# A diffusion block's head rebuilt: weights turned by VectorE, mixing tiles from a 0/1 table, loads and splits re-ordered

## Chip, cores and metric

One NeuronCore of one Trainium2 chip (trn2) runs the kernel. The metric is device microseconds of one execution; the time of a kernel is the median of its runs.

## What is computed

64 sequences of 32 rows and 512 columns (`x`), each with a condition vector of 128. Everything is float32. Cut to what matters:

```python
# condition: one 32x32 mixing matrix and one bias per sequence
h = gelu(cond @ W0 + b0); h = gelu(h @ W1 + b1)
att = softmax(h @ W2 + b2)                         # 64 x 8
agg_w = einsum('bk,koi->boi', att, weight)         # 64 x 32 x 32
agg_b = att @ bias_k                               # 64 x 32
hs = einsum('boi,bih->boh', agg_w, x) + agg_b[:, :, None]
# feed-forward on the 2048 rows of hs
top2 = sum of the two largest of hs @ gate_w       # 8 columns
shared = relu(hs @ up_w) ** 2 @ down_w             # 512 -> 1024 -> 512
routed = ((hs @ fc1_w @ expert_w) * top2) @ fc2_w  # 512 -> 256 -> 256 -> 512
out = x + layernorm(shared + routed) * gamma + beta
```

## The kernel before

**Tiling.** Four sequences of 32 rows fill the 128 partitions; such a tile is one of 16, and four tiles make a block of 512 tokens (`TB = 4`, `TOK = 512`, `NBLK = 4`). The mixing of a tile is a product with a block-diagonal matrix `mix[:, t, :]` of 128x128: four 32x32 blocks on the diagonal (one per sequence, from `agg`), zeros elsewhere. The result, `h`, lies transposed: HID in four chunks (c = 0 to 3) on the partitions, tokens along the free axis.

**Precision.** The large products run in float32 of reduced precision (`f32r`); each operand is split in a high part (rounded, `_hi`) and a low part (the difference, `_lo`), and a product is three: hi by hi, hi by lo, lo by hi (`three_products`, L932 to L934). ScalarE makes the high parts, VectorE the low ones.

**Stages of a block** on TensorE: up layer (eight column pieces m of 128, over four chunks c), latent product (two), gate product (L998), the mixing of the next block (L906), and the down layer with the routed part. Blocks 1 and 2 are a loop; block 0 and block 3 are written out. Each engine's order is the order in which its statements stand; semaphores tie the engines.

**The head** (until the first up product at 15.3 us) is what the change touches:

- SyncE's queue loads, in this order: `mlp_sb` (condition and W0), `b2_rows` (the bias of the logits, 8 values broadcast to 64 partitions), `experts_sb` in three pieces, `x_cur` in two, `up_w` in five pieces into `up_raw` (a view of `late`). After a wait for `rows_copied` come the store of the bias rows, `latents_sb`, `affine_sb`, and after the store `agg_b` for the later blocks; then `down_w`, once all of `up_w` is split. ScalarE's queue loads the kernels' weights (`weight_raw`), the rest of the two layers' weights (`mlp_sb`, W1, W2, b0, b1) and `bias_sb`.
- TensorE makes H1, H2 and the logits (L866, L875, L881), between them `WEIGHT_T` (L878): the product of a padded, turned weight tile with a table `repeat` of four unit matrices, which puts the turned weights on all four groups of 32 partitions. `fold_expert` (L859) multiplies the experts' matrix into fc2 once for all.
- VectorE turns the weights (L585), adds the logits' bias (L590), takes the maximum (L592); ScalarE makes the exponential (L449). VectorE copies `WEIGHT_T` out of PSUM (L602). TensorE spreads the attention over the partitions (`ATT_P`, L889). VectorE multiplies weights and attention (L608) and sums over the eight kernels (L612), in two pairs of tiles: this is `agg`.
- The mixing tiles of block 0 are copied from `agg` into `mix`, which GpSimd has zeroed (L372): three groups of the first pair and two of the second by ScalarE (L486), one by GpSimd (L389), two by VectorE (L668).
- GpSimd multiplies attention and the kernels' bias (`att_bias`, L380), ScalarE rounds it (L479), GpSimd subtracts (L394); TensorE's bias product (`FIRST_BIAS`, L923) puts the result on all partitions, behind three chunks of the first mixing (L912). ScalarE copies it to `agg_b` (L497), behind the rounding of the first piece of `up_w` (L461).
- VectorE: `first_mix_bias` (L636) adds the bias to a mixed chunk, `first_mix_low` (L640) makes its low part; ScalarE's `first_mix_high` (L474) the high part. `split_up` (L619) makes the low parts of `up_w`, piece 0 ahead of the first bias add, piece 1 behind it, the others at the end.
- In block 0 TensorE takes column pieces 0 and 1 together (`up_first_block`), six products for each chunk: L950, L952, L950, L952, then L956 twice; from piece 2 on L932 to L934.

In every later block GpSimd fills `mix` anew (`next_mix`, L405) by four copies of 32 partitions each, made of sums that VectorE has computed meanwhile.

## Time and profile before

| | |
|---|---|
| median of three runs | 256.69 us (256.10, 256.69, 256.84) |
| span of the profiled execution, first to last instruction | 254.6 us |
| TensorE busy | 248.0 us (97%), 1291 products |
| VectorE, ScalarE, GpSimd busy | 155.8, 81.8, 39.4 us |
| granted TensorE clock, mean | 0.995 |
| DMA | 15.60 MB; the 16 engines 60 to 90% busy in the first four of 40 slices |

The profile is of one execution. Its times count from the first instruction; the execution's own time is not given apart from the three runs, so its span is read beside their median, 2.1 us above it. PE is TensorE, PEld its weight loads, DVE is VectorE, ACT ScalarE, POOL GpSimd, SP SyncE; a q behind the name is the engine's queue, where it issues DMAs. A matmul of float32 goes in two passes, each with a row of its own; one of f32r in one.

### The profile page before, as it was taken

Reading aid. Unit: us, or ns where it says so; the run is one execution under the profiler, and the core shown is the slowest. Engines: PE = TensorE matmul, PEld = TensorE weight load, DVE = VectorE, ACT = ScalarE, POOL = GpSimd, SP = SyncE. Lnnn points to the kernel's source line nnn. Section 1 sums busy time; section 2 is a strip of 40 time slices with the busy share of each in tenths; the row PEclk is TensorE's granted clock in tenths of the full one; section 3 lists DMA queues with packets and bytes.
Section 4 is the critical chain, followed back from the end, with each engine's and each line's share of the span. In section 5 each row is a group of like instructions: output and inputs, shape, how many; then the busy total and the mean of one; then the engine's idle time right before and its main releaser. Section 6 shows DMA issues by size and latency. Waiting matters only on the chain.

```text
span 254.6 us, 3526 instructions
## 1 busy us (share of the span) xinstructions
PE 248.0 (97%) x1291; PEld 207.1 (81%) x1291; DVE 155.8 (61%) x272; ACT 81.8 (32%) x142; POOL 39.4 (15%) x45
## 2 busy tenths in 40 slices
PE   8999999999999999999999999999999999999992
PEld 7877887988888888888888888888888888788891
DVE  4798999944448964644447983464444953406453
ACT  4669856411003452321112534331111355202100
POOL 2400021000117120001114411001111700001110
PEclk9999999999999999999999999999999999999997
DMA  6994804001111400001111220000011100000111
GB/s 161 332 324 153 305 17 153 0 0 44 41 41 41 167 0 0 3 0 42 41 41 41 78 87 0 0 0 11 31 41 44 42 0 0 0 3 8 74 44 41
DMA packets 10444, 15.60 MB, mean 61 GB/s; under 512 B 1088, under 2 KB 4928, under 8 KB 10432
## 3 DMA queue, kind: packets, MB, share of 16 engines
q1 hardware_dynamic: 9984, 15.33, 17.6%
q8 instruction: 8, 0.13, 0.2%
q10 hardware_dynamic: 448, 0.11, 0.2%
q14 instruction: 4, 0.03, 0.0%
HBM read 11.23 MB, written 4.20 MB: 61 GB/s over the span
## 4 chain that ended last, share of the span: by engine, by line
PE 89%; DMA 3%; issue 2%; DVE 1%; SPq 1%; ACT 0%; POOL 0%; POOLq 0%; DVEq 0%
PE ps L932 27%; PE ps L934 27%; PE ps L933 27%; PE ps L906 4%; DMA late<-in_up_w_dram 3%; PE ps L998 2%; PE ps L950 1%; PE ps L956 1%; PE ps L952 1%; SPq L322 0%; POOL rstd L417 0%; DVE stats L714 0%; DVE y_buf L712 0%; DVE h_full L636 0%; ACT h_hi L474 0%
## 5 line engine op out<-in xcount | busy, mean ns | idle before, releaser
L932 PE MATMUL ps<-down_hi,sq_hi 128*128 128x512 f32 (+1 forms) x136 | 51.2, 377 | 0.0
L933 PE MATMUL ps<-down_lo,sq_hi 128*128 128x512 f32 (+1 forms) x136 | 51.2, 377 | 0.0
L934 PE MATMUL ps<-down_hi,sq_lo 128*128 128x512 f32 (+1 forms) x136 | 51.2, 376 | 0.0
L932 PE MATMUL ps<-h_hi,up_hi 128*128 128x512 f32 x120 | 46.8, 390 | 0.0
L934 PE MATMUL ps<-h_hi,up_lo 128*128 128x512 f32 x120 | 46.7, 389 | 0.0
L933 PE MATMUL ps<-h_lo,up_hi 128*128 128x512 f32 x120 | 46.7, 389 | 0.0
L417 POOL TENSOR_TENSOR rstd<-mv,half 128x1 f32<-128x1 f32 x16 | 15.3, 954 | 158.2 <-DVE mv L719 153.2
L512 ACT ACTIVATE relu_sq<-ps 128x512 f32<-128x512 f32 x32 | 19.1, 597 | 57.7 <-PE ps L934 44.3
L712 DVE TENSOR_TENSOR y_buf<-ps,y_buf 128x512 f32<-128x512 f32 x15 | 10.4, 692 | 41.0 <-PE ps L934 40.7
L685 DVE CAST sq_hi<-relu_sq 128x512 fp32r<-128x512 f32 x32 | 22.6, 706 | 16.2 <-ACT relu_sq L514 15.7
L932 PEld LDWEIGHTS ps<-down_hi,sq_hi 128*128 128x128 f32 x136 | 25.6, 188 | 4.7
L933 PEld LDWEIGHTS ps<-down_lo,sq_hi 128*128 128x128 f32 x136 | 25.6, 188 | 4.7
L934 PEld LDWEIGHTS ps<-down_hi,sq_lo 128*128 128x128 f32 x136 | 25.6, 188 | 4.7
L529 ACT ACTIVATE y_buf<-ps,top 128x512 f32<-128x512 f32 x15 | 10.2, 687 | 56.7 <-PE ps L934 56.7
L687 DVE TENSOR_TENSOR sq_lo<-relu_sq,sq_hi 128x512 fp32r<-128x512 f32 x32 | 26.5, 828 | 1.1
L932 PEld LDWEIGHTS ps<-h_hi,up_hi 128*128 128x128 f32 x120 | 22.5, 188 | 5.0 <-DVE up_lo L619 0.4
L934 PEld LDWEIGHTS ps<-h_hi,up_lo 128*128 128x128 f32 x120 | 22.5, 188 | 4.7
L933 PEld LDWEIGHTS ps<-h_lo,up_hi 128*128 128x128 f32 x120 | 22.5, 188 | 4.6
L514 ACT ACTIVATE relu_sq<-relu_sq 128x512 f32<-128x512 f32 x32 | 20.2, 632 | 1.0
L727 DVE SCALAR_TENSOR_TENSOR late<-y_buf,rstd,late 128x512 f32<-128x512 f32 x15 | 11.3, 752 | 7.6 <-POOL rstd L417 5.6
L410 POOL TENSOR_TENSOR late<-x_cur,affine_sb 128x2048 f32<-128x2048 f32 x3 | 14.2, 4750 | 2.8 <-DVE late L727 2.8
L932 PE MATMUL ps<-q_hi,lat_hi 128*128 128x512 f32 (+1 forms) x34 | 13.3, 390 | 0.0
(137 smaller groups left out, 308.7 us busy)
## 6 DMA issues: line engine op xcount, KB each, us to landing
out_dram<-late SPq DMA_DIRECT2D x15, 256.0 KB, 2.0
x_cur<-in_x_dram SPq DMA_DIRECT2D x3, 1024.0 KB, 5.2
late<-in_down_w_dram SPq DMA_DIRECT2D x4, 512.0 KB, 5.3
late<-in_up_w_dram SPq DMA_DIRECT2D x3, 512.0 KB, 8.8
x_cur<-in_x_dram SPq DMA_DIRECT2D x2, 512.0 KB, 7.2
experts_sb<-in_experts_dram SPq DMA_DIRECT2D x3, 256.0 KB, 3.5
agg_b<-aggb_dram SPq DMA_DIRECT2D x1, 768.0 KB, 4.9
latents_sb<-in_latents_dram SPq DMA_DIRECT2D x1, 528.0 KB, 4.8
```

The costliest lines, as they stand in the source:

```text
L410: nc.gpsimd.tensor_tensor(x_beta, x_cur[:, :, :], beta_b.unsqueeze(1).to_broadcast([P, TB, HID]), ALU.add).then_inc(xbeta_ready, 1)
L417: nc.gpsimd.tensor_tensor(rstd[:, :], mv[:, 1:2], half[:, :], ALU.pow).then_inc(rstd_done, 1)
L512: nc.scalar.activation(relu_sq[:, m % 2, :], ps[:, UP_BANK[m], :], ACT.Relu).then_inc(relu_done, 1)
L514: nc.scalar.activation(relu_sq[:, m % 2, :], relu_sq[:, m % 2, :], ACT.Square).then_inc(square_done, 1)
L529: nc.scalar.mul(y_buf[:, t % 2, :], routed(t), top2[:, t:t + 1]).then_inc(scaled_done, 1)
L685: nc.vector.tensor_copy(sq_hi[:, m, :], relu_sq[:, m % 2, :]).then_inc(sq_hi_ready, 1)
L687: nc.vector.tensor_tensor(sq_lo[:, m, :], relu_sq[:, m % 2, :], sq_hi[:, m, :].bitcast(fp32), ALU.subtract).then_inc(sq_lo_ready, 1)
L712: nc.vector.tensor_tensor(y, shared(t), y, ALU.add).then_inc(y_done, 1)
L727: nc.vector.scalar_tensor_tensor(out=out_buf[:, t, :], in0=y, scalar=rstd[:, :], in1=x_beta[:, t, :], op0=ALU.mult, op1=ALU.add).then_inc( ...
L932: nc.tensor.matmul(dst, a_hi, b_hi, start=first, stop=False)
L933: nc.tensor.matmul(dst, a_hi, b_lo, start=False, stop=False)
L934: return nc.tensor.matmul(dst, a_lo, b_hi, start=False, stop=last)
```

## The change

- The bias of the logits no longer comes as a broadcast load and a VectorE add: it is a second product into the same PSUM range, a row of ones by `bias_sb`'s last eight columns. Maximum and exponential read PSUM.
- The load of both layers' weights moves from ScalarE's queue to the second place of SyncE's. The load of the latents goes ahead of the wait for `rows_copied`.
- VectorE turns the weights four times, once for each group of 32 partitions; the table, the product and the PSUM copy go. GpSimd reorders them (`weight_T`).
- A table `own_seq` of 128x4 zeros and ones says which sequence of a tile a partition belongs to. The mixing tiles are the product of `agg` and this table, both broadcast: for block 0 two VectorE operations (a pair of tiles each), for later blocks one GpSimd operation in the place of four copies. The zeroing of `mix` goes.
- ScalarE copies the bias rows earlier and rounds the third piece of `up_w` between the second and third chunk. The low part of piece 1 of `up_w` is made by GpSimd. TensorE takes, for each chunk of the first block, both products with `up_hi` first, then both with `up_lo`, then both with `h_lo`.

```diff
             sp.dma_start(mlp_sb[:, 0:NB + D], mlp[:, 0:NB + D]).then_inc(mlp_loaded[0], 16)
-            sp.dma_start(b2_rows[:, :], kernels[0, C * C + C:C * C + C + K].partition_broadcast(NB)
-                         ).then_inc(b2_loaded, 16)
+            sp.dma_start(mlp_sb[:, NB + D:], mlp[:, NB + D:]).then_inc(mlp_loaded[1], 16)
...
+            sp.dma_start(latents_sb[:, :, :], latents_v).then_inc(latents_loaded, 16)
             sp.wait_ge(rows_copied, 1)
             sp.dma_start(aggb_dram.rearrange("(b o) -> b o", o=C), aggb_rows[:, :]).then_inc(rows_stored, 16)
-            sp.dma_start(latents_sb[:, :, :], latents_v).then_inc(latents_loaded, 16)
...
-            nc.gpsimd.memset(mix[:, :, :], 0.0).then_inc(const_ready, 1)
             nc.gpsimd.memset(half[:, :], -0.5).then_inc(const_ready, 1)
             nc.gpsimd.memset(bias_rows.bitcast(mybir.dt.uint32), 0).then_inc(const_ready, 1)
+            pool.wait_ge(weight_t_ready, G)
+            nc.gpsimd.tensor_copy(weight_T[:, :, :], weight_t.rearrange("p (k o) -> p o k", o=C)
+                                  ).then_inc(weightT_copied, 1)
...
+            second = slice(P, 2 * P)
+            pool.wait_ge(up_hi_ready, 2)
+            nc.gpsimd.tensor_tensor(up_lo[:, :, second], up_raw[:, :, second], up_hi[:, :, second].bitcast(fp32),
+                                    ALU.subtract).then_inc(up_lo1_ready, 1)
...
-                for g in range(G):
-                    if g > 0:
-                        pool.wait_ge(mix_ready, G * b + g)
-                    r = slice(g * C, (g + 1) * C)
-                    nc.gpsimd.tensor_copy(mix[r, :, r], agg[r, bass.ds((b + 1) * TB, TB), :]).then_inc(mix_ready, 1)
+                nc.gpsimd.tensor_tensor(mix[:, :, :].rearrange("p t (g o) -> p t g o", g=G),
+                                        agg[:, bass.ds((b + 1) * TB, TB), :].unsqueeze(2).to_broadcast([P, TB, G, C]),
+                                        own_seq[:, :].unsqueeze(1).unsqueeze(3).to_broadcast([P, TB, G, C]),
+                                        ALU.mult).then_inc(mix_ready, 1)
...
             bias_high(0)
-            first_mix_tiles(0)
             bias_high(1)
-            first_mix_tiles(1)
+            act.wait_ge(rows_done, 1)
+            nc.scalar.copy(aggb_rows[:, :], AGGB_ROWS).then_inc(rows_copied, 1)
             act.wait_ge(first_terms_ready, 2)
...
+                dve.wait_ge(own_seq_ready, 1)
+                dve.wait_ge(first_agg_ready, pair + 1)
+                nc.vector.tensor_tensor(mix[:, ts, :].rearrange("p t (g o) -> p t g o", g=G),
+                                        agg[:, ts, :].unsqueeze(2).to_broadcast([P, 2, G, C]),
+                                        own_seq[:, :].unsqueeze(1).unsqueeze(3).to_broadcast([P, 2, G, C]),
+                                        ALU.mult).then_inc(mix0_ready, 1)
...
             first_mix_bias(0)
-            split_up(1)
             first_mix_bias(1)
...
             pe.wait_ge(gelu_done, 2)
-            nc.tensor.matmul(LOGIT, hid2[:, :], w2_sb, start=True, stop=True).then_inc(logit_done, 1)
+            nc.tensor.matmul(LOGIT, hid2[:, :], w2_sb, start=True, stop=False)
+            pe.wait_ge(bias_loaded, 16)
+            nc.tensor.matmul(LOGIT, ones[0:K, 0:NB].bitcast(fp32), bias_sb[0:K, C:C + K], start=False, stop=True
+                             ).then_inc(logit_done, 1)
```

The order of instructions shows two of the places. GpSimd in the head, before, from its work on the attention on (`y_buf` holds `att_bias`, `sq_lo` the bias parts):

```order
L380 TENSOR_TENSOR y_buf<-att_T,bias_sb 16x256 [waits attT_copied,bias_loaded]
L380 TENSOR_TENSOR y_buf<-att_T,bias_sb 16x256
L389 COPY mix<-agg 32x2x32 [waits first_agg_ready,attb_ready,const_ready]
L394 TENSOR_TENSOR sq_lo<-y_buf,sq_lo 8x256 [waits attb_hi_ready0,mix0_pool]
L394 TENSOR_TENSOR sq_lo<-y_buf,sq_lo 8x256 [waits attb_hi_ready1]
L405 COPY mix<-agg 32x4x32 [waits xbeta_ready,next_agg_ready,mix_done,affine_loaded]
L405 COPY mix<-agg 32x4x32 [waits mix_ready] x3
```

and after (`late` is where `up_raw` lies):

```order
L374 TENSOR_TENSOR y_buf<-att_T,bias_sb 16x256 [waits attT_copied,bias_loaded]
L374 TENSOR_TENSOR y_buf<-att_T,bias_sb 16x256
L383 TENSOR_TENSOR sq_lo<-y_buf,sq_lo 8x256 [waits attb_hi_ready0,attb_ready]
L383 TENSOR_TENSOR sq_lo<-y_buf,sq_lo 8x256 [waits attb_hi_ready1]
L387 TENSOR_TENSOR up_lo<-late,up_hi 128x4x128 [waits up_hi_ready]
L394 TENSOR_TENSOR mix<-agg,own_seq 128x512 [waits xbeta_ready,mix_done,next_agg_ready,own_seq_ready,affine_loaded]
```

The copy into `mix` is gone, the split of the second piece of `up_w` has come in behind the bias parts, and one product stands for four copies.

VectorE from the first product of weights and attention to the low parts of the first chunks, before:

```order
L608 TENSOR_TENSOR relu_sq<-weight_T,ps 128x512 [waits attP_done,weightT_copied]
L612 TENSOR_REDUCE agg<-relu_sq 128x64 [waits first_terms_ready]
L608 TENSOR_TENSOR relu_sq<-weight_T,ps 128x512
L612 TENSOR_REDUCE agg<-relu_sq 128x64 [waits first_terms_ready]
L668 COPY mix<-agg 32x2x32 [waits first_agg_ready,const_ready]
L668 COPY mix<-agg 32x2x32
L619 TENSOR_TENSOR up_lo<-late,up_hi 128x4x128 [waits up_hi_ready]
L636 TENSOR_TENSOR h_full<-ps,agg_b 128x512 [waits mix_done,bias_copied]
L619 TENSOR_TENSOR up_lo<-late,up_hi 128x4x128 [waits up_hi_ready]
L636 TENSOR_TENSOR h_full<-ps,agg_b 128x512 [waits mix_done]
L640 TENSOR_TENSOR h_lo<-h_full,h_hi 128x512 [waits h_hi_ready]
```

and after:

```order
L586 TENSOR_TENSOR relu_sq<-weight_T,ps 128x512 [waits attP_done,weightT_copied]
L590 TENSOR_REDUCE agg<-relu_sq 128x64 [waits first_terms_ready]
L594 TENSOR_TENSOR mix<-agg,own_seq 128x256 [waits first_agg_ready,own_seq_ready]
L586 TENSOR_TENSOR relu_sq<-weight_T,ps 128x512
L590 TENSOR_REDUCE agg<-relu_sq 128x64 [waits first_terms_ready]
L594 TENSOR_TENSOR mix<-agg,own_seq 128x256 [waits first_agg_ready,own_seq_ready]
L603 TENSOR_TENSOR up_lo<-late,up_hi 128x4x128 [waits up_hi_ready]
L620 TENSOR_TENSOR h_full<-ps,agg_b 128x512 [waits mix_done,bias_copied]
L620 TENSOR_TENSOR h_full<-ps,agg_b 128x512 [waits mix_done]
L624 TENSOR_TENSOR h_lo<-h_full,h_hi 128x512 [waits h_hi_ready]
```

A mixing product stands behind each sum, in the place of two copies behind both, and the split between the first two bias adds is gone.

## Rows read from the trace of the kernel before

**Rows 1.** The page's chain, a wait of TensorE's loads, its timeline at 20.97 us.
```profile
PE 89%; DMA 3%; issue 2%; DVE 1%; SPq 1%; ACT 0%; POOL 0%; POOLq 0%; DVEq 0%
...
PEld ps L932 <- DVE up_lo L619: 0.4, 1, 0.4
...
20.97 0.50 PE L932 MATMUL ps<-h_hi,up_hi 128*128 128x512 f32 x1
```
**Rows 2.** The chain that ended last, in order of time (start us, us, what).
```profile
4.38 8.03 DMA late<-in_up_w_dram
12.43 0.63 ACT up_hi L461
13.08 0.52 DVE up_lo L619
13.69 0.70 DVE h_full L636
14.41 0.63 ACT h_hi L474
...
15.29 0.47 PE ps L950
```
**Rows 3.** DMA issues (KB, us to landing), queues' timeline, the page's 40 slices.
```profile
late<-in_up_w_dram SPq DMA_DIRECT2D x1, 256.0 KB, 8.0
...
1.18 0.56 SPq L319 DMA_DIRECT2D b_rows<-in_kernels_dram  x1
1.18 0.48 ACTq L435 DMA_DIRECT2D mlp_sb<-in_mlp_dram  x1
...
GB/s 161 332 324 153 305 17 153 0 0 44 41 41 41 167 0 0 3 0 42 41 41 41 78 87 0 0 0 11 31 41 44 42 0 0 0 3 8 74 44 41
```
**Rows 4.** ScalarE's timeline (start us, us), and a group of VectorE (busy us, mean ns).
```profile
5.47 1.28 ACT L446 ACT_TABLE_LOAD   x1
...
6.88 0.29 ACT L449 ACTIVATE att_exp<-logit_sb,neg_max 64x8 f32<-64x8 f32 x1
...
L585 DVE STREAM_TRANSPOSE h_full<-h_full 32x256 f32<-32x256 f32 x1 | 0.4, 432 | 0.1
```
**Rows 5.** TensorE's timeline in the mixing of block 0.
```profile
10.83 1.58 PE L912 MATMUL ps<-mix,x_cur 128*128 128x128 f32 x12 [0.17 <-ACT mix L486]
...
12.48 2.39 PE L912 MATMUL ps<-mix,x_cur 128*128 128x128 f32 x20
```
**Rows 6.** VectorE's timeline in the head.
```profile
9.19 0.69 DVE L612 TENSOR_REDUCE agg<-relu_sq 128x64 f32<-128x512 f32 x1
...
14.29 0.68 DVE L619 TENSOR_TENSOR up_lo<-late,up_hi 128x512 fp32r<-128x512 f32 x1
...
15.49 0.68 DVE L640 TENSOR_TENSOR h_lo<-h_full,h_hi 128x512 fp32r<-128x512 f32 x1
```
**Rows 7.** GpSimd's timeline in the head.
```profile
8.91 1.18 POOL L380 TENSOR_TENSOR y_buf<-att_T,bias_sb 16x256 f32<-16x256 f32 x2 [6.46 <-ACT att_T L456]
10.22 0.23 POOL L389 COPY mix<-agg 32x64 f32<-32x64 f32 x1
10.53 1.40 POOL L394 TENSOR_TENSOR sq_lo<-y_buf,sq_lo 8x256 fp32r<-8x256 f32 x2
```
**Rows 8.** Timelines of GpSimd and VectorE where both work on SBUF tiles.
```profile
1.93 0.52 POOL L374 MEMSET sq_lo<- 128x512 uint32 x1
...
1.83 0.69 DVE L578 COPY sel<-sel_g 64x128 f32<-64x128 f32 x1
...
197.42 4.93 POOL L410 TENSOR_TENSOR late<-x_cur,affine_sb 128x2048 f32<-128x2048 f32 x1 [0.99 <-DVE late L727]
...
197.88 5.02 DVE L687 TENSOR_TENSOR sq_lo<-relu_sq,sq_hi 128x512 fp32r<-128x512 f32 x1
```
**Rows 9.** Timelines of TensorE and VectorE at the mixing of the second block.
```profile
43.97 3.84 PE L906 MATMUL ps<-mix,x_cur 128*128 128x128 f32 x32
...
43.30 0.68 DVE L624 TENSOR_TENSOR q_lo<-ps,q_hi 128x512 fp32r<-128x512 f32 x1
```

More of the change, by code:

```diff
@@ L446, in _ @@
             nc.scalar.activation(warm[:, :], warm[:, :], ACT.Exp).then_inc(warmed, 1)
-            act.wait_ge(logit_ready, 1)
+            act.wait_ge(logit_done, 1)
             act.wait_ge(max_done, 1)
-            nc.scalar.activation(att_exp[:, :], logit_sb[:, :], ACT.Exp, bias=neg_max[:, :],
+            nc.scalar.activation(att_exp[:, :], LOGIT, ACT.Exp, bias=neg_max[:, :],
                                  accum_out=exp_sum[:, :]).then_inc(exp_done, 1)
@@ L479, in bias_high @@
                 nc.scalar.copy(bias_parts[:, cols], att_bias[:, cols]).then_inc(attb_hi_ready[part], 1)
-            def first_mix_tiles(pair):
-                act.wait_ge(first_agg_ready, pair + 1)
-                for g in ((0, 1, 2), (0, 1))[pair]:
-                    r = slice(g * C, (g + 1) * C)
-                    ts = slice(2 * pair, 2 * pair + 2)
-                    nc.scalar.copy(mix[r, ts, r], agg[r, ts, :]).then_inc(mix0_act, 1)
-            act.wait_ge(const_ready, 4)
+            act.wait_ge(const_ready, 3)
             bias_high(0)
-            first_mix_tiles(0)
             bias_high(1)
-            first_mix_tiles(1)
+            act.wait_ge(rows_done, 1)
+            nc.scalar.copy(aggb_rows[:, :], AGGB_ROWS).then_inc(rows_copied, 1)
             act.wait_ge(first_terms_ready, 2)
@@ L497, in _ @@
             nc.scalar.copy(agg_b[:, 0:TOK], FIRST_BIAS).then_inc(bias_copied, 1)
-            act.wait_ge(rows_done, 1)
-            nc.scalar.copy(aggb_rows[:, :], AGGB_ROWS).then_inc(rows_copied, 1)
             split_up(1)
-            for c in range(HC):
-                first_mix_high(c)
-            for i in range(2, len(UP_COLS)):
+            first_mix_high(0)
+            first_mix_high(1)
+            split_up(2)
+            first_mix_high(2)
+            first_mix_high(3)
+            for i in range(3, len(UP_COLS)):
                 split_up(i)
@@ L584, in _ @@
             dve.wait_ge(weight_loaded, 16)
-            nc.vector.transpose(weight_t[:, :, :].rearrange("i k o -> i (k o)"),
-                                weight_raw[:, :, :].rearrange("o k i -> o (k i)")).then_inc(weight_t_ready, 1)
+            for g in range(G):
+                nc.vector.transpose(weight_t[g * C:(g + 1) * C, :],
+                                    weight_raw[:, :, :].rearrange("o k i -> o (k i)")).then_inc(weight_t_ready, 1)
             dve.wait_ge(logit_done, 1)
-            dve.wait_ge(b2_loaded, 16)
-            nc.vector.tensor_tensor(logit_sb[:, :], LOGIT, b2_rows[:, :], ALU.add).then_inc(logit_ready, 1)
-            dve.wait_ge(logit_ready, 1)
-            nc.vector.tensor_reduce(neg_max[:, :], logit_sb[:, :], AX.X, ALU.max, negate=True).then_inc(max_done, 1)
+            nc.vector.tensor_reduce(neg_max[:, :], LOGIT, AX.X, ALU.max, negate=True).then_inc(max_done, 1)
             dve.wait_ge(exp_done, 1)
@@ L661, in mix_low @@
                                         ALU.subtract).then_inc(h_lo_ready, 1)
-            dve.wait_ge(const_ready, 2)
-            dve.wait_ge(first_agg_ready, 2)
-            for g in (2, 3):
-                r = slice(g * C, (g + 1) * C)
-                nc.vector.tensor_copy(mix[r, 2:TB, r], agg[r, 2:TB, :]).then_inc(mix0_dve, 1)
             split_up(0)
@@ L925, in _ @@
             pe.wait_ge(x_loaded, 16)
-            pe.wait_ge(mix0_act, 5)
-            pe.wait_ge(mix0_dve, 2)
-            for c in range(HC):
+            pe.wait_ge(mix0_ready, 2)
+            first_mix_tiles(0, (2, 3)).then_inc(mix_done, 1)
+            for c in range(1, HC):
                 first_mix_tiles(c, (2, 3)).then_inc(mix_done, 1)
```

73 lines of the change are left out of this document (27 added, 46 removed).

## Prediction

> **What bounds the kernel now.** I read the chain that ended last first: TensorE holds 89% of the span. Then TensorE's waits: behind the first product of the up layer its weight loads wait for other work only once for long, 0.4 us for `up_lo` ahead of the product at 20.97, of which about 0.1 us is lost (the products stand 0.32 us apart there, 0.23 elsewhere) [rows 1]. So from the up layer's start to the tail TensorE is the bound, and the change leaves its products as they are, but for the order inside groups of six. It can give or take time in two ways only: by moving the start of the up layer, or by opening a gap behind it.
>
> What sets that start, 15.29 us, is the same chain in order of time [rows 2]: the first columns of `up_w` land at 12.4, ScalarE rounds them (`up_hi`, 0.63), VectorE subtracts (`up_lo`) and adds the bias to the first mixed chunk at 13.69, ScalarE rounds the sum (14.41), TensorE starts. That is 2.88 us behind the landing. The bias copy stands behind `up_hi` in ScalarE's queue, so it hangs on that landing too.
>
> **The change, part by part.**
>
> *Loads.* The first `up_w` piece lands 8.0 us after its issue at 4.38 [rows 2, 3]; it waits behind the bytes ahead of it on SyncE's queue. Out of that queue goes a 2 KB broadcast whose issue took 0.56 us; in comes a load of the weights of both layers, whose issue took 0.48 us on ScalarE's queue [rows 3]. Over both queues the bytes ahead of `up_w` are the same but for 2 KB. All issues behind come 0.08 us earlier, and I take 0.1 us for the landing. Bounds: 0.56 us earlier (the whole issue saved) and 0.2 us later (69 KB more on this queue, at the 332 GB/s of the page's second slice [rows 3]). The latents' load goes ahead of the store of the bias rows; it stands behind all of `up_w` before and after, and the rows come back for the second block, so this costs nothing.
>
> *Softmax part.* Out go a product of 256 columns that spreads the weights, a VectorE add, a VectorE copy and three small fills; in come three more transposes of 0.43 us [rows 4] while VectorE waits for the logits, a copy on GpSimd, which is idle until 8.91 [rows 7], and a small product for the logits' bias. None of it shortens the path, as the exponential starts at 6.88 behind a table load that holds ScalarE from 5.47 to 6.75 [rows 4]. The fold product that now stands ahead of the logits, of 256 columns too, takes the place of the product that left. Price 0, below nothing too: the table load hides both.
>
> *Mixing tiles.* Now copies on three engines fill the tiles, and TensorE starts mixing at 10.83 [rows 5]. In their place stands one VectorE product of 128x256 with two SBUF inputs, wanted when the first sum ends at 9.88 [rows 6]. GpSimd is then in the second half of its attention-times-bias product, until 10.09 [rows 7]. These collide: while GpSimd ran a sum of 4.93 us, a VectorE subtraction with two SBUF inputs took 5.02 us, and one without GpSimd beside it takes 0.68 [rows 6, 8]. So the product starts at 10.09. Its cost lies between half and all of the 0.69 us of 512 elements; I take 0.42, nearer the half since the elements are half, and it ends at 10.5. Mixing starts at 10.6, 0.2 earlier. GpSimd's two subtractions (0.70 each [rows 7]) follow, 10.5 to 11.9, and TensorE's bias product, behind three chunks, wants them at 11.95. The first finished chunk, 2.7 us after the start of mixing (12 passes, the bias product, 8 of the 20 passes [rows 5]), comes at 13.3 where it was 13.5. That is ahead of the end of `up_lo`, 13.6, so this gain is hidden by the landing. VectorE's second mixing product ends near 12.4, TensorE wants it at 12.7.
>
> *Start of the up layer.* The order behind the landing is unchanged on ScalarE, so TensorE starts 2.88 us behind it again, at 15.2. VectorE no longer splits the second piece (0.60 us, the distance from 14.29 to the next operation [rows 6]); GpSimd does, from 14.15, when ScalarE has rounded it. No row has its price. A quarter of the sum of 2048 elements is 1.23 us [rows 8], twice the subtraction of 256 is 1.40 [rows 7]; I take 1.3. It ends at 15.5, and TensorE wants it as fourth product, at 15.9. But `h_lo` of the first chunk has two SBUF inputs, is wanted at 15.0 and finds GpSimd reading until 15.5; it ends at 16.2, as before [rows 6]. So the fifth product comes at 16.3 as before, and the 0.1 us of the landing is given back. The wait at 20.97 goes, since VectorE has 0.6 us less to do. Sum of the head: -0.1 (landing) +0.1 (port) -0.1 (last wait) = -0.1 us; with the bounds of the split alone it is -0.2 to 0.
>
> The Trainium skill, SBUF — State Buffer, section Who interferes with whom, has a rule here: a VectorE instruction with two SBUF inputs and a GpSimd instruction that reads SBUF exclude each other for the whole instruction, one with at most one SBUF input does not contend. By that rule, the trace agrees: the first VectorE sum (one input) took its usual 0.69 us inside GpSimd's product. Were the bias adds to contend as well, the head would be 0.7 us longer and the sum +0.6.
>
> *Later blocks.* Four GpSimd copies that fill the mixing tiles become one product of 512 elements, 1.2 to 1.4 us by the same two rows. In the first block it meets a busy VectorE and pushes it back by up to 1.4 us. The tightest reader behind is TensorE's third mixed chunk, which wants the second `q_lo`: that ends at 43.98, and the chunk begins halfway into a stretch of 3.84 us from 43.97, at 45.9 [rows 9]. Slack 1.9 us, cost 0; without it, up to 1.4 us. In the loop even the 5.02 us row leaves TensorE dense.
>
> Sum: 254.6 - 0.1 = 254.5 us of span. The profiled execution is known by its span; the median of the three runs, 256.69, is 2.1 us above it, and I carry that over: 256.6.
>
> **Rivals.**
>
> *A, slower: VectorE's first mixing product does not get in between GpSimd's operations.* GpSimd pauses some 0.13 us between its product and the next operation (10.09 to 10.22 [rows 7]). Early in the head a VectorE copy that stands from 1.83 on took 0.69 us, to 2.52; a GpSimd fill that began after it, at 1.93, ran its usual 0.52 us, to 2.45 [rows 8]. There VectorE did not get in ahead. If it doesn't here, it waits for both subtractions, until 11.6; mixing starts at 12.1, the first chunk is done at 14.8, the first bias add comes at 14.9 in place of 13.69: +1.2, less the 0.1 of the last wait, 257.8. If it waits for one, +0.5: 257.2. Against it: GpSimd waits for its own semaphore in that pause, with no second operation begun. It decides from the point at which the mixing product ends later than about 10.9. Chance 0.12, of it 0.08 for both.
>
> *B, faster: `up_w` lands 0.4 us or more earlier,* if the broadcast's 64 small pieces held the queue. Then the first mixed chunk (13.3) is the next limit, the bias add starts at 13.4, and with the last wait gone the time is 256.2. For it: a whole issue of 0.56 us leaves. Against it: one of 0.48 takes its place, and behind it the queue is full, so bytes count. Chance 0.18.
>
> *C, the head's gain and loss cancel,* my forecast: 256.6, chance 0.70.
>
> **How the numbers follow.** A measurement of this kernel can tell about 0.3% (0.8 us) from no change; its three runs spread by 0.74. Past +0.8 are the full rival A (0.08) and a split on GpSimd of over 2 us (0.02): slower 0.10. Past -0.8 is B only with runs that fall low: 0.12. The rest, 0.78, is within. Likeliest 256.6; the range takes in B, A with one subtraction and the spread of the medians: 255.9 to 257.3.
>
> **What the profile would show.** Right: `up_w` lands at 12.2 to 12.5; the first mixing product on VectorE ends near 10.5 with GpSimd's subtraction pushed behind it; the up layer starts at 15.1 to 15.3; `h_lo` of the first chunk runs when GpSimd's split ends, at 15.4 to 15.6; TensorE is at the third column piece at 20.8 to 21.0 and dense from there. Wrong: mixing starts after 11.2 (A), a landing before 12.0 (B), a wait of TensorE for the second piece's `up_lo`, or a gap near 46 us.

## Result and the profile after

The changed kernel takes 255.81 us (median of 13 runs, 255.73 to 256.22) where the kernel before, measured beside it, takes 256.65 (median of 13; one of them, at 888.48 us, stands far off, and without it the median is 256.55): ratio 0.9974, 95% interval 0.9966 to 0.9981. The span of the profiled execution fell from 254.6 to 254.0 us (254.55 to 253.97 from the records), its own time is 255.75. So it is faster by about 0.7 us by the ratio (0.5 to 0.9), 0.26%, and by 0.6 us of span: below the 0.3% that I had drawn as the line, and more than the 0.1 that I had forecast.

The same chain in order of time shows where it begins [rows 2]:

```profile
4.10 7.91 DMA late<-in_up_w_dram
12.03 0.63 ACT up_hi L453
12.68 0.67 DVE up_lo L603
13.39 0.70 DVE h_full L620
14.12 0.63 ACT h_hi L466
...
14.99 0.70 PE ps L926 x2
```

The up layer starts at 14.99 where it started at 15.29: -0.30. `up_w` landed at 12.01, 0.4 earlier than before, and the bias add follows 1.38 us behind that instead of 1.28, because a second thing holds it: the first mixed chunk. The timeline of the head of the changed kernel (start us, us) shows it, in [rows 5 to 7]'s terms:

```profile
8.87 1.18 POOL L374 TENSOR_TENSOR y_buf<-att_T,bias_sb 16x256 f32<-16x256 f32 x2 [3.28 <-ACT att_T L448]
...
9.95 0.43 DVE L594 TENSOR_TENSOR mix<-agg,own_seq 128x256 f32<-128x256 f32 x1
10.12 1.52 POOL L383 TENSOR_TENSOR sq_lo<-y_buf,sq_lo 8x256 fp32r<-8x256 f32 x2
...
10.33 0.30 PE L879 MATMUL ps<-bias_sb,att_T 8*64 8x32 f32 x2
10.56 1.60 PE L889 MATMUL ps<-mix,x_cur 128*128 128x128 f32 x12
...
11.92 0.48 PE L899 MATMUL ps<-sq_lo 128*128 128x512 f32 x1
...
13.39 1.29 DVE L620 TENSOR_TENSOR h_full<-ps,agg_b 128x512 f32<-128x512 f32 x2
13.73 1.27 POOL L387 TENSOR_TENSOR up_lo<-late,up_hi 128x512 fp32r<-128x512 f32 x1 [2.08 <-ACT up_hi L453]
...
14.77 0.78 DVE L624 TENSOR_TENSOR h_lo<-h_full,h_hi 128x512 fp32r<-128x512 f32 x1
```

Mixing starts at 10.56, the eight passes that finish the first chunk end at 13.29, and 0.1 us behind that the bias add begins, at 13.39. Before, the same chunk was finished at 13.54 and the add began at 13.69, 0.05 us behind what the chunk alone would have allowed (13.54 + 0.10).

The rest lies between the start and the third column piece. The waits of 14 to 22 us (engine line, what it waited for, total us, times, longest), of the changed kernel:

```profile
...
PEld ps L926 <- issue: 0.5, 1, 0.5
ACT h_hi L466 <- DVE h_full L620: 0.5, 1, 0.5
PE ps L926 <- ACT h_hi L466: 0.4, 1, 0.4
```

and of the kernel before, where two waits of TensorE's loads are left that the changed kernel has not, for `up_lo` [rows 1] and for the first `h_lo`:

```profile
...
PEld ps L950 <- issue: 0.6, 1, 0.6
PE ps L950 <- ACT h_hi L474: 0.4, 1, 0.4
...
DVE up_lo L619 <- ACT up_hi L461: 0.3, 1, 0.3
PEld ps L956 <- DVE h_lo L640: 0.2, 1, 0.2
```

From the first product of the up layer to the second one of the third piece it takes 5.79 us (14.99 to 20.78), before 6.01 (15.29 to 21.30). In the records the products stand 0.23 apart, but for the first distance of 0.31 that both kernels have; before, three more are longer, 0.28 (between the first two products with `h_lo`), 0.32 and 0.33 (third piece), together 0.24 over. The two parts, -0.30 and -0.22, are 0.52 of the 0.58 us by which the span fell. The last 0.06 goes between there and the mixing of the second block, without a wait that I could name; from its first product to the end both profiles take the same 210.58 us.

### The profile page after: what moved, and what is told of

The parts are those of the page before. It is cut to its first block, busy times and chain, and to the rows that moved or that the text cites. A ratio compares the mean times of both kernels' runs of the same rounds, so it can differ in the third digit from the quotient of the medians.

```text
span 254.0 us, 3492 instructions
## 1 busy us (share of the span) xinstructions
PE 247.5 (97%) x1291; PEld 207.0 (82%) x1291; DVE 157.4 (62%) x271; ACT 80.7 (32%) x137; POOL 38.4 (15%) x36
## 3 DMA queue, kind: packets, MB, share of 16 engines
HBM read 11.23 MB, written 4.20 MB: 61 GB/s over the span
## 4 chain that ended last, share of the span: by engine, by line
PE 89%; DMA 3%; issue 2%; DVE 2%; SPq 1%; ACT 0%; POOL 0%; POOLq 0%; DVEq 0%
PE ps L908 27%; PE ps L910 27%; PE ps L909 27%; PE ps L883 4%; DMA late<-in_up_w_dram 3%; PE ps L978 2%; PE ps L926 1%; PE ps L936 1%; POOL rstd L409 0%; PE ps L929 0%; PE ps L932 0%; SPq L313 0%; DVE stats L692 0%; DVE y_buf L690 0%; DVE h_full L620 0%
## 5 line engine op out<-in xcount | busy, mean ns | idle before, releaser
L663 DVE CAST sq_hi<-relu_sq 128x512 fp32r<-128x512 f32 x32 | 23.9, 747 | 14.4 <-ACT relu_sq L500 13.8
L665 DVE TENSOR_TENSOR sq_lo<-relu_sq,sq_hi 128x512 fp32r<-128x512 f32 x32 | 27.3, 852 | 1.1
L908 PE MATMUL ps<-q_hi,lat_hi 128*128 128x512 f32 (+1 forms) x34 | 13.3, 391 | 0.0
## 6 DMA issues: line engine op xcount, KB each, us to landing
out_dram<-late SPq DMA_DIRECT2D x15, 256.0 KB, 2.0
experts_sb<-in_experts_dram SPq DMA_DIRECT2D x3, 256.0 KB, 3.6
```

The source lines that it names most:

```text
L663: nc.vector.tensor_copy(sq_hi[:, m, :], relu_sq[:, m % 2, :]).then_inc(sq_hi_ready, 1)
L665: nc.vector.tensor_tensor(sq_lo[:, m, :], relu_sq[:, m % 2, :], sq_hi[:, m, :].bitcast(fp32), ALU.subtract).then_inc(sq_lo_ready, 1)
L908: nc.tensor.matmul(dst, a_hi, b_hi, start=first, stop=False)
```

## The experiments

All had the kernel before run beside them, on three chips: before took 256.43 us (37 runs) beside before_loads, after_copies, after_b2_back and after_dve_split; 256.44 (31 runs) beside after_again, after_pe_order and the two with an early bias add; 256.52 (29 runs) beside the other four. Every ratio is against the kernel before, also that of a variant of the changed kernel; the measure for such a variant is the control, after_again, with 0.9981. Where some executions lie 2 us high (4 of 12 in after_copies and in after_dve_split, 2 of 12 in after_both_early) the ratio is drawn up by them and the median hardly. The table has the landmarks of each profile, in us: the landing of `up_w`'s first piece, start of mixing, end of the passes that finish the first chunk, first bias add, first product of the up layer, the way from there to the second product of the third piece (the expectations that speak of 5.56 us count to its first product), and the span.

| kernel | landing | mixing | chunk done | bias add | up layer | to 3rd piece | span |
|---|---|---|---|---|---|---|---|
| before | 12.41 | 10.83 | 13.54 | 13.69 | 15.29 | 6.01 | 254.55 |
| before_loads | 11.52 | 10.84 | 13.55 | 13.65 | 15.25 | 6.02 | 254.49 |
| before_mix | 12.67 | 10.59 | 13.33 | 13.95 | 15.54 | 6.02 | 255.17 |
| before_split | 11.79 | 11.18 | 13.88 | 13.98 | 15.58 | 5.79 | 254.57 |
| changed | 12.01 | 10.56 | 13.29 | 13.39 | 14.99 | 5.79 | 253.97 |
| after_again | 12.21 | 10.56 | 13.29 | 13.49 | 15.08 | 5.79 | 254.05 |
| after_copies | 11.23 | 10.76 | 13.54 | 13.64 | 15.24 | 5.78 | 254.21 |
| after_b2_back | 12.13 | 11.41 | 14.13 | 14.24 | 15.84 | 5.78 | 254.81 |
| after_dve_split | 12.52 | 10.61 | 13.33 | 13.80 | 15.39 | 5.82 | 254.40 |
| after_pe_order | 12.30 | 10.56 | 13.29 | 13.58 | 15.18 | 5.76 | 254.13 |

A profile is one execution. The spans of all executions are recorded too, to 0.1 us, and their medians are: before 254.6 (37 and 31 runs) and 254.7 (the 29 runs beside before_mix, before_split and after_both_early), before_loads 254.5, before_mix 255.1, before_split 254.2, changed 254.0, after_again 254.1, after_pe_order 254.0, after_both_early 253.85; of the lower eight of twelve, after_copies 254.3 and after_dve_split 254.35. By them the part in before_split alone is worth 0.5 us, as much as the control's whole change (0.5).

In every row of the table the bias add begins at the later of two times: 0.10 us behind the chunk, or 1.28 us behind the landing. That is 13.65 from the chunk against 12.80 from the landing in before_loads, 13.43 against 13.95 in before_mix, 13.39 against 13.29 in the changed kernel.

### One part alone, on the kernel before

**The loads.**

```
-            sp.dma_start(b2_rows[:, :], kernels[0, C * C + C:C * C + C + K].partition_broadcast(NB)
-                         ).then_inc(b2_loaded, 16)
+            sp.dma_start(mlp_sb[:, NB + D:], mlp[:, NB + D:]).then_inc(mlp_loaded[1], 16)
...
-            act.dma_start(mlp_sb[:, NB + D:], mlp[:, NB + D:]).then_inc(mlp_loaded[1], 16)
             act.dma_start(bias_sb[:, :], kernels[0:K2, C * C:]).then_inc(bias_loaded, 16)
+            act.dma_start(b2_rows[:, :], kernels[0, C * C + C:C * C + C + K].partition_broadcast(NB)
+                         ).then_inc(b2_loaded, 16)
```

> The kernel before with the load of both layers' weights in second place of SyncE's queue and the 2 KB broadcast of the logits' bias moved to the end of ScalarE's queue (third place there, as before a load stood third). Theory 1 (the issue time on SyncE's queue decides): the next issues come earlier and the first up_w piece lands at 12.0 to 12.1 as in the changed kernel; the bias add is then held by the first mixed chunk (ready 13.5), as mixing starts at 10.83 as before: up layer starts at 15.1 to 15.3, time 0 to 0.2 us below the kernel before. Rival (the 64 small pieces of the broadcast cost the engines, wherever they are issued): the landing stays at 12.3 to 12.4, time as before.

256.30 us, ratio 0.9995 (0.9986 to 1.0003): no change that shows. `up_w` landed 0.9 us earlier, and the up layer began 0.04 earlier. The chain of this run goes through the mixing, not through the landing:

```profile
10.84 1.58 PE ps L912 x12
12.41 0.24 PE ps L923
12.65 0.91 PE ps L912 x8
13.65 0.70 DVE h_full L636
14.38 0.63 ACT h_hi L474
```

**The mixing tiles.** Edit: in the first block the copies on ScalarE, GpSimd and VectorE give way to the change's VectorE product.

```
-            pe.wait_ge(mix0_pool, 1)
-            pe.wait_ge(mix0_act, 3)
+            pe.wait_ge(mix0_ready, 1)
```

> The kernel before with one part of the change: the mixing tiles of the first block are filled by one VectorE product for each pair of tiles instead of copies on three engines; loads, softmax part and splits stay as before. Theory 1 (the first mixed chunk was as late as the landing, so both had to move): mixing starts at 10.6 us, the first chunk is done at 13.3, the bias add comes at 13.4 if up_w lands by 12.1 and 1.28 us behind the landing if later; up layer 15.0 to 15.2 against 15.29, time 0.05 to 0.3 us under the kernel before. Theory 2 (my prediction: the mixing tiles are hidden by the landing): the up layer starts at 15.2 to 15.3 whatever the mixing does.

256.92 us, ratio 1.0010 (1.0001 to 1.0018). Mixing began 0.24 earlier, the chunk was done 0.21 earlier, and none of it arrived: the landing came at 12.67, the add at 13.95. That is 1.28 us behind the landing, as theory 1 has it for a late one; but with a landing this late theory 2 has the same, so the run doesn't part them. That the chunk is a limit of its own is shown by before_loads and by after_copies. That the kernel is slower is not all explained. In the profile 0.25 us of the 0.61 is the later start, and the rest, 0.37, lies behind the last store, in the stretch in which the engines sign off (254.62 to 255.17, before 254.37 to 254.55). Why, I can't say.

**The split on GpSimd.**

```
-                        pe.wait_ge(up_lo_ready, m + 1)
+                        pe.wait_ge(up_hi_ready, m + 1)
...
-            split_up(2, 2)
+            split_up(2)
+            split_up(3)
```

(and GpSimd subtracts the second piece, high, high, low, low instead of high, low, high, low).

> The kernel before with the other part: GpSimd splits the second piece, the six products go high, high, low, low, and the third piece has a split of its own; mixing tiles and loads as before. Expected by both theories: the up layer's start stays within 0.1 us of 15.3. Theory 1 (0.2 us of the gain come behind the start): from the start to the third column piece 5.8 us where the kernel before takes 6.0, time 0.2 us under the kernel before. Theory 2 (my prediction: 0.1 us of it goes, and the port gives 0.1 back): time within 0.1 us of the kernel before.

256.12 us, ratio 0.9982 (0.9973 to 0.9990): 0.26 to 0.7 us faster. Theory 1 had 0.2, theory 2 falls; why it is more than the 0.22 that the profile shows behind the start is open. It also is most of what the whole change gains (0.9974, 0.9981), so by the times alone the loads and the mixing product together can't be told from nothing; what they give is read from the landmarks. In the profiled execution the first mixing was late (11.18, the softmax part ended 0.35 us later than before), yet the way to the third piece is 5.79: both waits are gone.

### Parts undone, on the changed kernel

**The control.**

> The changed kernel once more, as the measure for the runs beside it. Expected under every theory: 255.8 to 256.1 us against 256.4 to 256.7 of the kernel before, up layer's start 14.9 to 15.1 us, third column piece of up_w 5.8 us behind it. If some of its executions lie 2 us high as those of its variants did on this chip, the height of those is the changed kernel's own behaviour here and not that of the variants' edits.

255.93 us against 256.44, ratio 0.9981 (0.9972 to 0.9989). It repeats the result. Its landing, 12.21, is 0.2 us later than in the first profile, and its add is bound by it (12.21 + 1.28 = 13.49).

**Copies again in place of the mixing product** (the reverse of the mixing edit above).

> The changed kernel with the mixing tiles of block 0 copied by three engines as before. Theory 1 (with the earlier landing the first mixed chunk is the second, equal limit): mixing starts near 10.8, the first chunk is done near 13.5, the first bias add starts at 13.6 in place of 13.39: up layer start 15.2, time +0.2 us over the changed kernel. Rival (the landing alone decides): start stays at 15.0, time unchanged.

256.43 us, ratio 1.0028 (1.0001 to 1.0055). With the earliest landing of all, 11.23, the bias add came at 13.64, 0.25 us later than in the changed kernel. The landing without the mixing product is worth 0.05 us at the bias add (13.64 against 13.69 in the kernel before). By the spans the kernel is 0.2 us above the control, as theory 1 has it. Its median time is 0.5 above, as high as that of the kernel before, and the rest lies outside the span: its executions take 2.09 us more than their spans, those of the others with several executions 1.8 to 1.9. Why is open.

**The old order of the loads**, with the broadcast back in SyncE's second place (nothing reads it) and the layers' second half on ScalarE's queue.

> The changed kernel with the loads as before: broadcast of the logits' bias in second place of SyncE's queue (its values are not used), second half of the layers' weights on ScalarE's queue. Theory 1 (landing of up_w plus 2.9 us sets the up layer's start): landing 12.4, start 15.2 to 15.3, time 0.2 to 0.35 us over the changed kernel. Rival (the gain is the mixing's earlier start and the landing is not on the path): start stays at 15.0 and the time within 0.1 us of the changed kernel.

256.06 us, ratio 0.9993 (0.9973 to 1.0014). The profiled execution can't be compared: the second half landed late and pushed the whole head by 0.85 us, as its chain has it (`mlp_sb` on ScalarE's queue is the chain's first long piece):

```profile
0.74 0.41 ACTq L430
1.19 3.83 DMA mlp_sb<-in_mlp_dram
5.04 0.32 ACT hid L437
```

What the loads are worth stays open: by the medians 0.1 us (0.37 under the kernel before, where the control is 0.51 under), by the ratios, as an estimate from the two intervals, from nothing to 0.9. In the ten profiles with both parts of this load at the head of SyncE's queue the layers' weights had landed by 3.5 us; here the second came at 5.0; the other profiles with it on ScalarE's queue have 3.2 to 3.6, so one late load explains this execution, and not the order.

**The second piece's split back on VectorE**, between the first two bias adds.

```
-            nc.gpsimd.tensor_tensor(up_lo[:, :, second], up_raw[:, :, second], up_hi[:, :, second].bitcast(fp32),
-                                    ALU.subtract).then_inc(up_lo1_ready, 1)
...
             first_mix_bias(0)
+            dve.wait_ge(up_hi_ready, 2)
+            nc.vector.tensor_tensor(up_lo[:, :, P:2 * P], up_raw[:, :, P:2 * P], up_hi[:, :, P:2 * P].bitcast(fp32),
+                                    ALU.subtract).then_inc(up_lo1_ready, 1)
```

> The changed kernel with the second up_w piece split by VectorE between the first two bias adds, as before, in place of GpSimd. Theory 2 (the offload removes the stall at the third column piece and the wait for h_lo): up layer start unchanged at 15.0, h_lo of the first chunk 0.5 us later (about 15.3 to 16.0), TensorE reaches the third column piece about 0.1 to 0.3 us later with respect to the up layer's start than in the changed kernel (5.56 us): time +0.1 to +0.3. Rival (the order of the six products made the difference): time unchanged.

256.18 us, ratio 1.0016 (0.9990 to 1.0042). The landing was late, 12.52, so only the piece behind the start says something: 5.82. The distance of 0.28 at the first `h_lo` products is back (0.05 us), the wait for the third piece's `up_lo` is not. Before, one subtraction of 128x1024 gave the third and fourth piece together, from 19.69 to 20.92, and TensorE's weight load for that piece, due at 20.66, waited for it until 20.97; here the third piece has its own of 0.68, the first of these four in VectorE's timeline, and is done at 20.07, where TensorE's load for the piece comes at 20.76:

```profile
19.38 3.56 DVE L599 TENSOR_TENSOR up_lo<-late,up_hi 128x512 fp32r<-128x512 f32 x4
```

So by this profile GpSimd's split gives 0.03 to 0.05 of the 0.22 us behind the start (the median of the spans is 0.25 above the control's, more than that; later landings could do it, but no second profile shows them). For the rest it isn't needed: the divided `split_up(2, 2)` brings the piece 0.5 us forward, and ScalarE's earlier rounding of it or VectorE's lighter queue some 0.4; before_split has the dividing and the lighter queue without ScalarE's new order, this kernel the dividing and the order. As an estimate the dividing alone would do: 20.92 - 0.54 is 20.38, ahead of 20.66. The runs don't separate them.

**The old order of the products.**

```
+                        pe.wait_ge(up_lo_ready if m == 0 else up_lo1_ready, 1)
+                        nc.tensor.matmul(ps[:, UP_BANK[m], :], up_lo[:, c, cols], h_hi[:, c, :],
+                                         start=False, stop=False)
```

> The changed kernel with the first six products of the up layer in the old order (high, low, high, low instead of high, high, low, low), so TensorE wants GpSimd's split of the second piece at the fourth product as before, but the product that needs the rounded second piece at the third. Theory 1 (order plays no part, the 0.2 us behind the start come from the work that VectorE has less): time within 0.1 us of the changed kernel, from the up layer's start to the third column piece 5.8 us. Theory 2 (the order saves part of it): the way to the third piece is 5.9 to 6.0 us and the span 0.1 to 0.2 us longer.

255.91 us, ratio 0.9987 (0.9972 to 1.0001); 5.76 to the third piece. Beside the control's 255.93 and 5.79 the order plays no part that shows.

### The collision on VectorE's and GpSimd's tiles

**Two more products on GpSimd**, without a pause behind the attention-times-bias product, into a tile that nothing reads.

```
+            for extra in (0, 1):
+                nc.gpsimd.tensor_tensor(
+                    port_test[:, extra * TOK // 2:(extra + 1) * TOK // 2].rearrange("k (b o) -> k b o", o=C),
...
+            pool.wait_ge(port_done, 2)
```

> The changed kernel with two products of 16x256 added on GpSimd that follow its attention-times-bias product without a wait and write a tile that nothing reads: GpSimd works without pause from 8.9 to 11.2 us while VectorE wants its first mixing product, with two SBUF inputs, at 9.84. Theory 1 (VectorE gets in at the next boundary between two GpSimd operations): the mixing product ends at 10.4 and GpSimd's next operation starts late by about 0.3 us. Theory 2 (it gets in only when GpSimd pauses, my rival A): the mixing product ends at 11.2 to 11.6, and mixing starts 0.8 to 1.0 us later than 10.56.

One execution, 257.4 us, span 255.2. The head's timeline:

```profile
8.93 1.18 POOL L376 TENSOR_TENSOR y_buf<-att_T,bias_sb 16x256 f32<-16x256 f32 x2 [3.26 <-ACT att_T L457]
...
10.01 0.42 DVE L603 TENSOR_TENSOR mix<-agg,own_seq 128x256 f32<-128x256 f32 x1
10.08 1.40 POOL L382 TENSOR_TENSOR port_test<-att_T,bias_sb 16x256 f32<-16x256 f32 x2
...
11.55 1.58 POOL L392 TENSOR_TENSOR sq_lo<-y_buf,sq_lo 8x256 fp32r<-8x256 f32 x2
11.86 0.69 DVE L603 TENSOR_TENSOR mix<-agg,own_seq 128x256 f32<-128x256 f32 x1
...
12.48 1.21 DVE L612 TENSOR_TENSOR up_lo<-late,up_hi 128x512 fp32r<-128x512 f32 x1
```

VectorE's product began at 10.01 and took its usual 0.42 us, and GpSimd's added pair took 1.40 us in place of 1.18: theory 1. But this boundary is only half a test. The product came 0.105 us behind the end of its sum, as in the changed kernel (9.84 to 9.95), and GpSimd's row before it ended at 10.11, so VectorE had hardly to wait. The second mixing product is the real one. It stood from 11.86, while GpSimd's first subtraction ran to 12.27 and the second was queued behind it without a pause (12.24); it ended at 12.55 (0.69 in place of 0.42), and the second subtraction took 0.89 in place of 0.72: VectorE went ahead of it. So rival A falls. `up_lo` then waited for the second subtraction (1.21 in place of 0.69). In these rows no wait is longer than one GpSimd instruction.

### Trying to go further

**The first chunk and its bias add earlier.**

```
-            split_up(0)
             dve.wait_ge(bias_copied, 1)
             first_mix_bias(0)
+            split_up(0)
...
-            first_mix_tiles(HC - 1, (0, 1))
...
             first_mix_tiles(0, (2, 3)).then_inc(mix_done, 1)
+            first_mix_tiles(HC - 1, (0, 1))
```

> The changed kernel with the last passes of the first mixed chunk moved ahead of the fourth chunk's first tiles on TensorE, and VectorE's first bias add ahead of its split of the first piece. Theory (the first mixed chunk, not the landing, now holds the bias add at 13.4 us): the chunk is done 0.7 us earlier or so, at 12.7; the bias add then hangs on ScalarE's copy of the bias, which stands behind its rounding of the landed piece, so it starts at 13.1 to 13.3 and the up layer at 14.7 to 14.9, 0.1 to 0.3 us earlier than in the changed kernel. Rival (the landing holds everything): the up layer starts at 15.0 and the time stays.

256.68 us, ratio 1.0015 (0.9994 to 1.0037), and 0.75 us above the control. The start was as expected, 14.79, though the first chunk was done at 13.05 and not at 12.7: only four passes of 0.11 us had moved out of its way, and its own last passes then waited for VectorE's second mixing product, which ends at 12.22, and began at 12.37. But VectorE's split now met GpSimd's:

```profile
13.76 1.27 POOL L387 TENSOR_TENSOR up_lo<-late,up_hi 128x512 fp32r<-128x512 f32 x1 [2.12 <-ACT up_hi L453]
13.80 1.77 DVE L603 TENSOR_TENSOR up_lo<-late,up_hi 128x512 fp32r<-128x512 f32 x1
...
15.63 0.50 PE L929 MATMUL ps<-h_hi,up_lo 128*128 128x512 f32 x1
...
16.10 0.67 DVE L624 TENSOR_TENSOR h_lo<-h_full,h_hi 128x512 fp32r<-128x512 f32 x1
```

It stood 1.77 us in place of 0.69, and waited 1.1 of it for GpSimd's to end; the second add and `h_lo` stand in VectorE's queue behind it, and the products of the first group lost 1.1 us (6.93 to the third piece). Neither theory had seen this. It is the size that the rule of the Trainium skill gives (SBUF — State Buffer, Who interferes with whom: the one that issues first holds the ports for its whole instruction), applied to a pair that I had made overlap myself.

**The same with ScalarE's copies in the new order too** (bias copy ahead of `up_hi` of the first piece, `h_hi` of the first chunk ahead of that of the second piece).

> As the run with the early first chunk, and ScalarE also copies the bias before it rounds the first piece, and rounds the first sum before the second piece. Theory (the first mixed chunk holds the bias add): bias add at 12.8 to 13.0 us, then the rounding of the first piece and of the sum follow, up layer at 14.5 to 14.8, time 0.2 to 0.4 us under the changed kernel. Rival (the landing plus the split of the landed piece holds the start, at 12.0 + 0.6 + 0.7 + the rounding of the sum): no earlier than 14.9, time within 0.1 us of the changed kernel.

258.52 us, ratio 1.0057 (1.0033 to 1.0082). This can't be read without one thing: four of its seven executions took 258.5 to 258.9, and the one of them that was profiled had a head in which each pass of 128x256 on TensorE from 4.9 us on took 0.43 us in place of 0.21, so that mixing began at 12.47. The other three took 256.7 to 257.2, still 0.8 us above the control or more; no profile shows them. So the start of the up layer tests neither theory. Behind the start the profile has a loss that the slow head doesn't explain, 7.19 us to the third piece: ScalarE rounds the second piece only at 16.21, GpSimd's split stands from 16.90, takes 1.70 us in place of 1.27 beside a VectorE subtraction that began at 16.77, and the fourth product waits for it until 18.64.

**Both limits moved, VectorE's order left alone.**

```
             for i, (m, n) in enumerate(UP_COLS):
                 cols = slice(m * P, (m + n) * P)
                 sp.dma_start(up_raw[:, :, cols], up_v[:, :, cols]).then_inc(up_loaded[i], 16)
+                if i == 0:
+                    sp.dma_start(x_cur[:, 2:TB, :], x_v[:, 2:TB, :]).then_inc(x_loaded, 16)
...
-            first_mix_tiles(HC - 1, (0, 1))
...
             first_mix_tiles(0, (2, 3)).then_inc(mix_done, 1)
+            first_mix_tiles(HC - 1, (0, 1))
```

> The changed kernel with both limits of the first bias add moved: the first piece of up_w is issued ahead of the second half of the first inputs, and TensorE finishes the first mixed chunk ahead of the fourth chunk's first tiles; VectorE's order is left alone. Theory (landing plus split, and first mixed chunk, hold the bias add together): landing at 10.6 to 11.4 us, first chunk done at 12.7, ScalarE's bias copy ends at 13.0 to 13.1, so the bias add starts at 13.1 and the up layer at 14.6 to 14.8 where the changed kernel has 15.0; h_lo of the first chunk waits for GpSimd until 15.0 and takes back none or 0.1 us; time 0.2 to 0.4 us under the changed kernel, 1.0 us under the kernel before. Against it: the second half of the inputs lands 0.7 us later, at 12.0 to 12.3, and TensorE wants it at 12.3; if it comes after 12.8, nothing is gained.

255.63 us (255.30 to 257.75), ratio 0.9978 (0.9959 to 0.9997); ten of its twelve executions lie at 255.3 to 255.9. By medians it is 0.89 us under the kernel before, where the control was 0.51 under its own and the changed kernel of the first measurement 0.84; by the ratios (0.9978 beside 0.9981 and 0.9974), whose intervals overlap, they can't be told apart. So it beats the kernel before; that it beats the changed one is not shown by the times, only its profile has 0.2 us less. In the profile `up_w` landed at 10.43 and the inputs at 11.82, and ScalarE, VectorE and TensorE read:

```profile
12.50 0.58 ACT L483 COPY agg_b<-ps 128x512 f32<-128x512 f32 x1 [0.65 <-PE ps L900]
...
13.21 1.51 DVE L621 TENSOR_TENSOR h_full<-ps,agg_b 128x512 f32<-128x512 f32 x2 [0.34 <-PE ps L890]
...
14.65 0.85 DVE L625 TENSOR_TENSOR h_lo<-h_full,h_hi 128x512 fp32r<-128x512 f32 x1
...
14.81 0.70 PE L927 MATMUL ps<-h_hi,up_hi 128*128 128x512 f32 x2
```

The up layer starts at 14.81, 0.18 us earlier than in the changed kernel (5.79 to the third piece), and the span is 253.8. The limit is the first chunk still: it is done at 13.11 (12.7 was expected; as above its passes wait for the second mixing product, which here ends at 12.28), and the add follows 0.10 behind. The next one is close, the copy of the bias, which ends at 13.08.

## Why the prediction was right, and where not

The time was forecast as 256.6 with 255.9 to 257.3 for the range, "within 0.3%" at 0.78. The median of 255.81 lies 0.1 us below that range; carried over by the ratio to the 256.69 from which the forecast was made, it is 256.0, inside. Set against its own kernel before, the result is -0.7 us, inside the line of 0.8. But the forecast case, C, did not occur, so the range and the line held by their width and not by the account. What occurred is rival B's sum with more behind it. (B's terms, -0.29 for the add and -0.1 for the last wait, make 256.3 and not the 256.2 written there.)

*Landing.* Forecast 0.1 us earlier, came 0.4 (0.2 in the control). Over the thirteen profiles with the piece in its old place behind the inputs it came anywhere from 11.23 to 12.67 us, the old and the new order of the loads mixed among them, so one profile of before and one of after can't show what the order is worth. The mean landing is 12.25 in the four profiles with the old order and 11.86 in the nine with the new one, with ranges that overlap. My term was a number of one profile and should have been a range of over 1 us. Part of the 0.30 us at the start is therefore the luck of two profiles: in the control, with its landing at 12.21, it is 0.2.

*"So this gain is hidden by the landing."* This is the step that failed. The mixing start (forecast 10.6, came 10.56), the product (forecast 0.42 us, came 0.43) and the first chunk (forecast 13.3, came 13.29) were right, the start by two errors that cancel: the product did not stand until 10.09 for GpSimd but began at 9.95 and ended at 10.37, and TensorE's first pass came not 0.1 but 0.19 behind that, directly behind two small products of its own (L879). But I compared the new chunk with the old chain, and did not ask how far the old chunk lay behind it: 13.54 + 0.10 = 13.64 against 13.69. With the limits 0.05 us apart an earlier landing alone gives at most 0.05 (before_loads: 0.04), an earlier chunk alone nothing (before_mix), and both together moved the later of the two from 13.69 to 13.39. For the changed kernel "hidden" holds again where the landing is late (13.49 in the control).

*The port.* "`h_lo` ends at 16.2, as before, and the 0.1 us is given back" failed too. The split's price was right (forecast 1.3, came 1.27), its start was not: 13.73, not 14.15, because ScalarE no longer copies the rows ahead of it and the landing was earlier. It ended at 15.00, `h_lo` had been wanting since 14.77 and took 0.78 us in place of 0.68, and was done at 15.55, 0.6 earlier than before. Nothing was given back; instead the 0.05 us wait before the first `h_lo` product went.

*Last wait.* Forecast -0.1, came -0.19 (two distances, 0.09 and 0.10 over; I had counted one). The cause I gave, that VectorE has 0.6 us less to do, isn't needed for it: after_dve_split gives VectorE that work back and the wait stays away. I had overlooked an edit that the list of the change does not name either: `split_up(2, 2)` became `split_up(2)` and `split_up(3)`, so the third piece no longer waits for the fourth.

*Softmax part and loop.* Price 0 was right: the exponential starts at 6.88 as before. In the later blocks the mixing product takes 1.04 us (forecast 1.2 to 1.4) and no gap opens near 46 us.

*Rival A* (0.12) did not occur in the changed kernel, where VectorE's product ran from 9.95 to 10.37 without having to wait, and fell in after_port, by its second mixing product. The rule of the Trainium skill, SBUF — State Buffer, Who interferes with whom, stands: the two bias adds, with one SBUF input, overlapped GpSimd's split and took 0.69 and 0.68 us, and the pairs with two SBUF inputs excluded each other in all the rows above.

## What to carry to other kernels

When two chains end at one wait, write down both arrival times of the kernel before, and the difference, before pricing anything: a gain on the later one alone is worth at most that difference, one on the earlier alone nothing, and a change that moves both can win where each alone shows nothing. Take the arrival of a queued load from several profiles, not one. And an operation that gives two results to a reader who wants the first may be worth dividing (here an estimate, not tested alone).

## What had not been expected of the hardware

A VectorE row that waited for GpSimd ends about 0.13 us earlier than the sum of GpSimd's end and its own usual time. In after_early_bias the split's row ends at 15.03, and the VectorE subtraction of 0.68 us ended at 15.57, so it began its work at 14.89, 0.14 before that end. The row of the 5.02 us [rows 8] fits: 202.35 - 0.13 + 0.69 is 202.91, and it ended at 202.90. Whether GpSimd's row outlasts its reading, or VectorE had a part of its own time behind it while it waited, the rows don't tell.

Some executions lie 2 us high. In the profile of after_early_bias2, one of them, TensorE's passes of 128x256 take 0.43 us each from 4.9 to 10.6 us, twice as long as elsewhere, and the fold of the expert weights, which makes the chain there, ends that much later. TensorE's timeline (start us, us), first of that kernel, then of the changed one:

```profile
6.51 2.93 PE L837 MATMUL ps<-experts_sb 128*128 128x256 f32 x6
```

```profile
6.15 1.56 PE L837 MATMUL ps<-experts_sb 128*128 128x256 f32 x6
```

The table of stretches has a granted clock of 1.00 from 5 to 10 us in both, so the profile does not tell what held TensorE; it was as busy before 4.9 us in the one as in the other. First after_early_bias2, then the changed kernel (stretch, its length, busy time and count of PE, PEld, DVE, ACT and POOL, granted clock, share of the DMA engines, GB/s):

```profile
5.00:10.00 5.00, 5.00 (x17) 3.42 (x16) 0.69 (x4) 2.36 (x6) 0.56 (x1) 1.00 0.92 304
```

```profile
5.00:10.00 5.00, 4.88 (x23) 3.56 (x23) 2.08 (x6) 2.96 (x8) 1.72 (x3) 1.00 0.82 280
```

Executions as high occurred in the kernel before too (2 of 31, 1 of 37), in after_copies and after_dve_split 4 of 12 each, in the control 0 of 11. No profile shows one of those, so that they have the same cause is not shown.
